# Input loads of an audio tower: second pieces issued right behind the first pieces

### Which function is being tuned?

```python
def _L0_tok_ref(x, w_dw, b_dw, w_pw, b_pw, gamma, beta):
    h = jnp.transpose(x, (0, 2, 1))
    h = depthwise_conv(h, w_dw, taps=7, padding='SAME') + b_dw[None, :, None]
    h = jnp.einsum('od,bds->bos', w_pw[:, :, 0], h) + b_pw[None, :, None]
    h = jax.nn.relu(h)
    h = reduce_window(h, max, (1, 1, 2), (1, 1, 2), 'VALID')
    h = jnp.transpose(h, (0, 2, 1))
    y = jnp.real(jnp.fft.fft2(h))
    return layernorm(y) * gamma + beta
h = _L0_tok_ref(x, ...)
h = h + attn(layernorm(h), Wq, bq, Wk, bk, Wv, bv)
...
```

### What does the change do?

Two loads move up in the issue order.

The two loads of the second pieces move ahead of the six loads of `wpw`, of `ident` and of the ten loads for the folding. Nothing else changes.

```diff
             load(cols[:, :], "cols", "in_x0")
             load(A["x0"][:, 0:2], "x0a", "in_x0")
             load(A["x1"][:, 0:2], "x1a", "in_x0")
+            load(A["x0"][:, 2:8], "x0b", "in_x")
+            load(A["x1"][:, 2:8], "x1b", "in_x")
             for r, k, at, c0, c1 in ((slice(0, 128), 0, 0, 0, 128), (slice(0, 64), 1, 0, 0, 128), (slice(64, 128), 2, 0, 0, 128),
                                      (slice(0, 128), 0, 192, 128, C), (slice(0, 64), 1, 192, 128, C),
                                      (slice(64, 128), 1, 256, 128, C)):
...
                 sp.dma_start(natural[64:65, j, 1, 128:C], bias[1:2, 0:C1], allow_slow_non_contiguous=True)                    .then_inc(s["in_fold"], 16)
-            load(A["x0"][:, 2:8], "x0b", "in_x")
-            load(A["x1"][:, 2:8], "x1b", "in_x")
             half_spectrum = d["fd"].rearrange("p k (h c) -> p k h c", h=2)[:, :, :, 0:C // 2 + 1]
```

### Where does the old version spend its time?

One profiled execution on the slowest core, in us unless ns is written; L12 is line 12 of the kernel. 1 busy time (PEld: TensorE's weight loads), 2 busy tenths in 40 slices (PEclk: granted clock), 3 DMA queues, 4 the chain that ended last, 5 costly groups with the idle time before them and its releaser, 6 DMA issues. The chain is left out here.

```text
span 704.6 us, 13297 instructions
## 1 busy us (share of the span) xinstructions
PE 625.7 (89%) x4198; PEld 541.3 (77%) x4198; DVE 475.8 (68%) x1230; ACT 379.5 (54%) x1026; POOL 239.0 (34%) x443
## 2 busy tenths in 40 slices
PE   2878789879999989999999999999999999999535
PEld 1666579867777767888999988898789888997422
DVE  6799367767777761333384263766878689968896
ACT  3454344468888884444342235426672657385644
POOL 0388675558878764345200010001100100101101
PEclk9999999989999999999999999999999999999965
DMA  5900122100000001300000000000000000000000
GB/s 172 369 1 1 27 44 42 37 16 16 16 17 18 14 9 26 103 0 1 1 1 1 0 1 1 1 0 1 1 0 1 24 2 1 1 1 23 1 23 23
DMA packets 31327, 18.30 MB, mean 26 GB/s; under 512 B 24682, under 2 KB 29480, under 8 KB 30888
## 3 DMA queue, kind: packets, MB, share of 16 engines
q1 hardware_dynamic: 31272, 17.61, 8.8%
HBM read 16.03 MB, written 1.57 MB: 25 GB/s over the span
## 5 line engine op out<-in xcount | busy, mean ns | idle before, releaser
L588 PE MATMUL PS<-WD,G 128*128 128x192 f32 x960 | 165.2, 327 | 0.0
L588 PE MATMUL PS<-X,WU 128*128 128x512 f32 (+1 forms) x720 | 153.4, 365 | 3.4 <-ACT G L1195 1.4
L588 PEld LDWEIGHTS PS<-WD,G 128*128 128x128 f32 x960 | 155.7, 190 | 1.0
L1195 ACT ACTIVATE G<-PS,cols 128x512 f32<-128x512 f32 (+1 forms) x144 | 88.2, 617 | 113.5 <-PE PS L588 111.9
L588 PEld LDWEIGHTS PS<-X,WU 128*128 128x128 f32 x720 | 120.1, 188 | 28.0 <-ACT G L1195 4.1
L1165 ACT ACTIVATE E<-PS,nmC 128x128 f32<-128x128 f32 x192 | 67.5, 400 | 4.4 <-DVE nmC L1585 4.4
L2174 POOL TENSOR_TENSOR E<-E,rdC 128x512 f32<-128x512 f32 x48 | 49.1, 1041 | 23.8 <-DVE rdC L1598 20.6
L2259 POOL TENSOR_SCALAR rsF<-rsF 128x1 f32<-128x1 f32 x16 | 4.0, 248 | 145.6 <-ACT q2F L1320 145.6
L1375 DVE SCALAR_TENSOR_TENSOR cv<-x,cols,cv 128x512 f32<-128x512 f32 x80 | 48.1, 674 | 7.0 <-ACT cv L1054 7.0
L1165 ACT ACTIVATION_READ_ACCUMULATOR E<-PS,nmC 128x1 f32 x192 | 46.1, 240 | 0.0
L1375 DVE SCALAR_TENSOR_TENSOR H<-PS,comb,H 128x192 f32<-128x192 f32 x64 | 23.7, 408 | 31.9 <-PE PS L588 31.5
(11 more groups left out here) (268 smaller groups left out, 1340.5 us busy)
## 6 DMA issues: line engine op xcount, KB each, us to landing
raw<-in_w_ffn SPq DMA_DIRECT2D x32, 120.0 KB, 2.6
WD<-in_w_ffn SPq DMA_DIRECT2D x1, 2880.0 KB, 15.0
x<-in_x0b SPq DMA_DIRECT2D x1, 1572.0 KB, 6.5
rows<-in_rows SPq DMA_DIRECT2D x1, 1314.0 KB, 9.6
out<-H SPq DMA_DIRECT2D x3, 384.0 KB, 2.6
MIX<-in_w_in SPq DMA_DIRECT2D x1, 1024.0 KB, 5.0
x<-in_x1b SPq DMA_DIRECT2D x1, 786.0 KB, 8.2
x<-in_x0a SPq DMA_DIRECT2D x1, 524.0 KB, 3.9
```

Of the source, the lines that this page charges most:

```text
L588: return nc.tensor.matmul(o, l, r, start=start, stop=stop, **kw)
L1195: act.activation(q["G"][:, m, 0:size * T], up_bank(m)[:, 0:size * T], ACT.Gelu, bias=cols[:, HB + w * HCH + m:HB + w * HCH + m + 1]).then_ ...
```

### How fast was the old version?

| | |
|---|---|
| median of 3 runs | 706.63 us (704.9 to 706.79) |
| the profiled execution, its time | 706.43 us |
| the profiled execution, its span | 704.6 us |
| granted TensorE clock, mean | 0.962 |
| busy: PE / DVE / ACT / POOL | 89% / 68% / 54% / 34% |
| hardware queue of the loads | 31272 packets, 17.61 MB, 8.8% of 16 engines |

### What did the forecast say?

VectorE was taken to carry the chain where the change acts. Gains of 1.0 us (pair 2) and 0.3 (clock), less 0.3 (first pieces), were put at about 1.3: 706.6 - 1.3 = 705.3 us, range 703.4 to 707.4.

### Did it help?

The kernel needs nearly the same time, 0.29% more.

| | before | after |
|---|---|---|
| median of 22 runs | 706.38 us (704.57 to 709.64) | 708.33 us (706.04 to 711.43) |
| the profiled execution, its time | 706.43 us | 710.57 us |
| the profiled execution, its span | 704.6 us | 708.8 us |
| granted TensorE clock, mean | 0.962 | 0.958 |
| busy: PE / DVE / ACT / POOL | 89% / 68% / 54% / 34% | 89% / 67% / 54% / 34% |

The ratio of the times is 1.0029, with a 95% interval of 1.0017 to 1.0041: the change makes the kernel 0.29% slower, about 2.0 us. The profiled execution of the kernel after is 2.2 us slower than that kernel's own median, so its span exaggerates the loss.

What follows compares the result with a forecast made beforehand.

Steps and rivals of the forecast that it cites:

- the earlier start of pair 2: VectorE's taps of pair 2 start at 20.7 us, a gain of 1.0 us, up to 2.0 if the folding's loads are less late.
- the clock: TensorE ran at half clock from 24 to 26 us behind its pause; a shorter pause may spare some, counted as 0.3 us.
- the first pieces: They share the queue with the bulk issued behind them and may land 0.3 us later, cancelling the 0.3 us gain.
- VectorE sits idle 2.31 us for x1b: After pooling pair 0, VectorE idles from 19.45 us for ScalarE's first tap of pair 2, which waited for x1b until 20.84.
- The next gate: Pair 0's pointwise product, ending at 18.77 us, would let VectorE start near 19.75, a gain of at most 2.0 us.
- The small loads go out 1.0 us later: Behind 2.36 MB through by about 10 us, they let the folding start at 14.4 us and the product end at 19.8.
- A shift of VectorE's taps reaches the end undiminished: Nothing after VectorE's 21.76 us start depends on absolute time, so a shift there should reach the kernel's end in full.
- The strongest way to the other side: Small loads crawl behind the bulk: folding at 17.4 us, product's end at 22.8, 708.7 us; slower by over 0.3%: 0.11.

### Why was the prediction wrong?

The prediction said 705.3 us, 1.3 us faster, with 707.4 as its upper bound and 0.11 on "slower by over 0.3%". Measured were 708.33 us against 706.38, a ratio of 1.0029 (1.0017 to 1.0041): the other direction, outside the range. In the forecast's classes, 0.29% is just inside "within 0.3%", which had 0.57. The forecast's own terms (1.0 for the earlier start of pair 2, 0.3 for the clock, less 0.3 for the first pieces) add to 1.0 us and not to the 1.3 us that it used, which would be 705.6 us; that slip does not decide anything.

**Main cause.** The tokeniser works on pairs of sequences, and the second pieces, x0b and x1b, are the input from pair 2 on. The change takes the wait for them away, but delays the small loads issued behind them, and with those TensorE's first work, a folding of weights that stands ahead of pair 0's pointwise product. ScalarE may begin pair 2 only when that product is done, and VectorE's taps (its share of the convolution) follow. The folding starts at 17.04 us instead of 13.35, the product ends at 22.84 instead of 18.77, and VectorE's taps of pair 2 start at 23.86 instead of 21.76. In a run with all loads as before and nothing but the folding held back to 17.29 us, the taps started at 23.93 us and the kernel took 708.48 us against 706.36, the same ratio of 1.0029. So the late folding alone is enough for the loss. Twelve more runs of the changed kernel, beside those of the held-back one, had a median of 708.27 us; so what the bulk's place in memory traffic adds besides is under about 1 us, which is what the scatter of the runs leaves open.

Point by point:

- *VectorE sits idle 2.31 us for x1b, which is the gate of pair 2.* Right: with x1b early, that wait is gone. (The second pieces were issued 9.9 and 10.1 us earlier, a little more than the "some 9" of the forecast.)
- *The next gate is the pointwise product of pair 0, behind the folding.* Right: ScalarE's tap of pair 2 is released by that product at 22.94 us.
- *The small loads go out 1.0 us later, behind bulk that is through by about 10 us, and the folding starts at 14.4.* This is the step that failed: it priced the small loads' lateness by their issue alone and put their wait in the queue at nothing; the folding was 3.69 us late and not 1.0. The last of its loads was issued at 13.40 instead of 11.39 us, 2.01 us later: about 0.95 for the two issues moved ahead, and 1.00 because the six issues of `wpw` took 4.45 us instead of 3.45 with the bulk ahead of them. It then needed 17.04 - 13.40 = 3.64 us to land instead of 13.35 - 11.39 = 1.96, 1.68 us more. The bulk was not through by 10 us: x1b landed at 2.59 + 10.4 = 13.0 us. And the small loads, which before landed 1.96 to 3.3 us after their issue, now formed a backlog that landed only from about 12 us on, while the engines moved 199 and 87 GB/s, not the bulk's 374 to 378. From 14 to 16 us those engines were only 43% busy, and the last of these loads was issued after x1b had landed; so it waited not for the bulk itself but behind the backlog, and why that took 3.64 us stays open. The other 0.38 us of the product's 4.07 us of lateness is its own length, 4.04 us instead of 3.66.
- *The first pieces may land 0.3 us later.* They did not: ScalarE started at 5.93 us against 5.98. One queue served them first. With the two bulk loads issued by ScalarE on its own queue instead, they were 5.6 us late, and the kernel took 710.35 us. The Trainium skill, "DMA: Bandwidth & Descriptors", section "Queues, rings and completion order", says that each DMA engine takes the descriptors of one ring in order and alternates between the rings of different queues; both runs agree, by 4.3 us and 9.9 us to land x1a.
- *A shorter pause of TensorE may spare some of the half clock, 0.3 us.* The sign was right and the size too small for the trace at hand: the changed kernel has no pause there, its clock stays full, and the first Fourier product takes 1.58 us instead of 2.93. Against the first trace of the kernel before, this pays back 1.6 of the 2.1 us. But that stretch at half clock was in only two of three traces of the kernel before.
- *A shift of VectorE's taps reaches the end undiminished.* Not shown. The medians differ by 1.95 us and the taps of pair 2 by 2.10, which would fit, but single executions do not carry such a shift to the end: of three executions of the kernel before, the one whose taps of pair 3 started 1.6 us ahead of the first one's ended 1.4 us behind it (spans of 706.0 and 704.6 us).
- *The strongest way to the other side: the folding starts at 17.4 us, the tap of pair 2 starts 2.0 us later, 708.7 us.* This is what happened (17.04 us, 2.1 us, 708.33 us). The mechanism was found and priced, but only as the rival, with 0.11 on a loss of over 0.3%, though its one input, the start of the folding, was the least known term of the sum.

What stays open: how much of the 2 us arises by 32 us in a mean execution. There the kernel before stood at 31.43, 31.26 and 29.84 us in three traces, the kernel after at 31.93 and 32.43, and the held-back one at 32.00. The means differ by 1.3 us; whether the rest is chance among few traces or arises between 45 and 160 us, where the stretches at half clock move from execution to execution, was not settled. Nor is it known what the small loads wait for once the bulk has landed.

### What carries over to other kernels?

A load that is moved ahead moves every load behind it: before moving a bulk load up, find the engine that waits for the last of the small ones, and price that wait with the whole backlog of the queue, and with how long small loads take to land behind it, not with the time to issue them. Here 2.31 us of idle time on one engine was bought with 3.69 us on another. When a rival mechanism gives an exact chain of times, as the 17.4 us did here, its chance should follow from how uncertain its one input is, not from its place in the text.

### What did the runs show of the hardware?

- Small loads land late behind bulk: a 64 KB load took 3.3 us from issue to landing with 786 KB issued just ahead of it, 9.1 us with another 2.36 MB between, and 9.4 us with those 2.36 MB on another engine's queue. A second queue did not protect the small loads, and it lost the order that had protected the first pieces (4.3 against 9.9 us for 262 KB).
- Even the issue slows: six small loads took the sync engine 3.45 us to issue in the kernel before, 4.45 us behind the bulk, 4.03 us with the bulk on the other queue.
- TensorE starts at half pace whatever its first work is: eight transposes took 1.97 us as its first work and 1.04 us when the product went first; the twelve matmuls of that product took 5.95 us as first work, 3.66 to 4.75 us right behind the transposes, 5.90 us behind them and a pause of 1.10 us, and 3.18 us for a later pair. The list of clock changes in each trace has the rise to the full clock in this time, from 2.7 us after TensorE's first instruction (the first trace of the kernel before) to 8.4 us after it (the run with the pause). The profile's PEclk column prints 1.00 ahead of the rise, so there the pace of the matmuls has to be read instead.
- The granted clock after a pause differs between executions of one kernel: behind pauses of 1.90 and 1.34 us TensorE fell to 0.50 for 3.4 us, and behind one of 1.25 us in a third execution it did not. Nor did it behind one of 1.65 us in the kernel whose product stood ahead of the folding. The Trainium skill, "TensorE: Matmul & The Clock Gate", section "Part 1: The HAM clock gate", says that the activity monitor runs freely and does not restart with the kernel, so that the moment of the change varies from run to run. Two executions of the kernel after agree: the rise came 3.5 and 4.9 us after TensorE's first instruction, and pair 0's product took 4.04 and 4.75 us.
